# Route weights of a mixture of experts: repeated over partitions by transfers, in place of products with a 0/1 matrix

## The diff under test

The turned weights `rwT` are kept as one fp32 tile of 8 partitions x 1024 tokens. SyncE issues one transfer per expert, which reads the expert's row of `rwT` 64 times and writes it to 64 partitions of `own_weight`; two experts share a semaphore. VectorE multiplies by `own_weight` in SBUF and not by a PSUM bank. The banks set free make a ring of three for gate and up, with three buffers for silu. The shared chunk, which needs no weight, comes first in each half of the tokens, and its first step in the first batch element is issued before the weights are turned.

```diff
-            rwT = sb3("rwT", [E, 2, T], F32R)
+            rwT, own_weight = sb3("rwT", [E, T]), sb3("own_weight", [P, FC - 1, T])
...
-            STEPS = [(c, n) for n in range(2) for c in range(FC)]
+            STEPS = [(c, n) for n in range(2) for c in (FC - 1, *range(FC - 1))]
...
-            step_banks = [(6, 2, 3), (7, 4, 5)]
+            step_banks = [(2, 3), (4, 5), (6, 7)]
...
+            def spread_weights(sp, b):
+
+                sp.wait_ge(s_rwTs, 2 * b + 2)
+                if b:
+                    sp.wait_ge(s_hid, NS)
+                for e in range(E):
+                    half = (e % 2) * F
+                    sp.dma_start(own_weight[half:half + F, e // 2, :],
+                                 rwT[e:e + 1, :].unsqueeze(1).to_broadcast([1, F, T])).then_inc(s_ow[e // 2], 16)
...
-                    for n in range(2):
-                        dve.wait_ge(s_rwTs, 2 * b + n + 1)
-                        cols = slice(n * TB, (n + 1) * TB)
-                        nc.vector.tensor_tensor(rwT[:, 1, cols], bank[4 + n][0:E, :], rwT[:, 0, cols].bitcast(F32),
-                                                ALU.subtract).then_inc(s_rlo3, 1)
...
-                        link(nc.vector.tensor_tensor(sil[:, i % 2, :], bank[up][:, :], sil[:, i % 2, :], ALU.mult))
-                        nc.vector.tensor_tensor(dst, bank[weight][:, :], sil[:, i % 2, :], ALU.mult).then_inc(s_hid, 1)
+                        link(nc.vector.tensor_tensor(sil[:, m % 3, :], bank[up][:, :], sil[:, m % 3, :], ALU.mult))
+                        dve.wait_ge(s_ow[c], 32 * (b + 1))
+                        nc.vector.tensor_tensor(dst, own_weight[:, c, n * TB:(n + 1) * TB], sil[:, m % 3, :],
+                                                ALU.mult).then_inc(s_hid, 1)
...
                     if b:
                         down(b - 1, 0, 2)
+                    else:
+                        gate_up(0, 0)
...
-                    if i >= 2:
-                        pe.wait_ge(s_hid, NS * b + i - 1)
-                    weight, gate, up = step_banks[i % 2]
+                    if i == 0 and b:
+                        pe.wait_ge(s_fin, 2 * b)
+                    elif i == 1:
+                        pe.wait_ge(s_rwTs, 2 * b + 2)
+                    elif i == 2:
+                        pe.wait_ge(s_phq, 2 * b + 2)
+                    elif i >= 3:
+                        pe.wait_ge(s_hid, NS * b + i - 2)
+                    gate, up = step_banks[i % 3]
...
-                    if c < FC - 1:
-                        for x in range(2):
-                            nc.tensor.matmul(bank[weight][:, :], pick_r[:, c, :], rwT[:, x, cols], start=x == 0, stop=x == 1)
```

More of the change, by code:

```diff
@@ L113, in build @@
         w_gr, w_ur = sb("w_gr", [P, 2, FC, P], F32R), sb("w_ur", [P, 2, FC, P], F32R)
-        pick_r = sb("pick_r", [E, FC - 1, P], F32R)
         s_wr = sem("expert_weight_parts")
@@ L117, in build @@
         ebias, below = sb("ebias", [P, E]), sb("below_sb", [P, E, E])
-        pick = sb("pick_sb", [E, FC - 1, P])
         spread_sb = sb("spread_sb", [P, BT, P])
@@ L190, in _ @@
                                  (ebias[:, :], a["ebias"].rearrange("(o n) -> o n", o=1).to_broadcast([P, E])),
-                                 (below[:, :, :], a["below"]), (pick[:, :, :], a["pick"]),
+                                 (below[:, :, :], a["below"]),
                                  (spread_sb[:, :, :], a["spread"]),
@@ L632, in _ @@
                     stage(0, r)
-                pool.wait_ge(s_w, 16 * (8 + 2 * E + 4))
+                pool.wait_ge(s_w, 16 * (7 + 2 * E + 4))
                 for n, (dst, src) in enumerate(((w_gr, w_g), (w_ur, w_u))):
@@ L638, in _ @@
                     pool.tensor_tensor(dst[:, 1, :, :], src[:, :, :], dst[:, 0, :, :].bitcast(F32), ALU.subtract).then_inc(s_wr, 1)
-                pool.tensor_copy(pick_r[:, :, :], pick[:, :, :]).then_inc(s_wr, 1)
                 def clear_later(u, k, j):
@@ L715, in _ @@
                 nc.vector.memset(causal_sb[:, 0:TB - P], 0.0).then_inc(s_set, 1)
-                dve.wait_ge(s_w, 16 * (8 + 2 * E + 4))
+                dve.wait_ge(s_w, 16 * (7 + 2 * E + 4))
                 nc.vector.tensor_copy(causal_sb[:, TB - P:TB], later[:, :]).then_inc(s_set, 1)
@@ L863, in _ @@
                 pe.wait_ge(s_set, 3)
-                pe.wait_ge(s_w, 16 * (8 + 2 * E + 4))
+                pe.wait_ge(s_w, 16 * (7 + 2 * E + 4))
                 for i in range(NC):
@@ L916, in build @@
             kvs = sb3("kvs", [P, D + 1])
-            sil, hid = sb3("sil", [P, 2, TB]), sb3("hid", [P, FC, T])
+            sil, hid = sb3("sil", [P, 3, TB]), sb3("hid", [P, FC, T])
             z = sb3("z", [P, BT])
-            s_rlo3 = sem("rwT_lo")
+            s_ow = [sem(f"own_weight_in{c}") for c in range(FC - 1)]
             s_lg, s_sh, s_e, s_rw, s_rwT, s_rwTs = (sem("logits"), sem("shifted"), sem("weights_exp"), sem("route_weights"),
@@ L943, in _ @@
                 ov = out.rearrange("b (t p) d -> b p t d", p=P)
+                for b in range(B):
+                    spread_weights(sp, b)
                 for b in range(B):
@@ L976, in features @@
                         nc.scalar.activation(posq[:, n, :], negq[:, n, :], ACT.Exp).then_inc(s_eq, 1)
+                    if b:
+                        for o in s_ow:
+                            act.wait_ge(o, 32)
                     for n in range(2):
                         act.wait_ge(s_rwT, 2 * b + n + 1)
-                        nc.scalar.activation(rwT[:, 0, n * TB:(n + 1) * TB], bank[4 + n][0:E, :], ACT.Copy).then_inc(s_rwTs, 1)
+                        nc.scalar.activation(rwT[:, n * TB:(n + 1) * TB], bank[4 + n][0:E, :], ACT.Copy).then_inc(s_rwTs, 1)
                     act.wait_ge(s_KV, b + 1)
@@ L985, in silu @@
                     act.wait_ge(s_gu, m + 1)
-                    if m >= 2:
-                        act.wait_ge(s_hid, m - 1)
-                    nc.scalar.activation(sil[:, i % 2, :], bank[step_banks[i % 2][1]][:, :], ACT.Silu).then_inc(s_sil, 1)
+                    if m >= 3:
+                        act.wait_ge(s_hid, m - 2)
+                    nc.scalar.activation(sil[:, m % 3, :], bank[step_banks[i % 3][0]][:, :], ACT.Silu).then_inc(s_sil, 1)
                 features(0)
@@ L1054, in hidden @@
                     dst = hid[:, c, n * TB:(n + 1) * TB]
-                    weight, _, up = step_banks[i % 2]
-                    dve.wait_ge(s_sil, NS * b + i + 1)
+                    m = NS * b + i
+                    up = step_banks[i % 3][1]
+                    dve.wait_ge(s_sil, m + 1)
                     if c == FC - 1:
-                        nc.vector.tensor_tensor(dst, bank[up][:, :], sil[:, i % 2, :], ALU.mult).then_inc(s_hid, 1)
+                        nc.vector.tensor_tensor(dst, bank[up][:, :], sil[:, m % 3, :], ALU.mult).then_inc(s_hid, 1)
                     else:
-                        link(nc.vector.tensor_tensor(sil[:, i % 2, :], bank[up][:, :], sil[:, i % 2, :], ALU.mult))
-                        nc.vector.tensor_tensor(dst, bank[weight][:, :], sil[:, i % 2, :], ALU.mult).then_inc(s_hid, 1)
+                        link(nc.vector.tensor_tensor(sil[:, m % 3, :], bank[up][:, :], sil[:, m % 3, :], ALU.mult))
+                        dve.wait_ge(s_ow[c], 32 * (b + 1))
+                        nc.vector.tensor_tensor(dst, own_weight[:, c, n * TB:(n + 1) * TB], sil[:, m % 3, :],
+                                                ALU.mult).then_inc(s_hid, 1)
                 def linear(b, g):
@@ L1180, in down @@
                     ins.then_inc(s_dn, 1)
-                pe.wait_ge(s_wr, 5)
+                pe.wait_ge(s_wr, 4)
                 features(0)
                 for i in range(NS):
-                    gate_up(0, i)
+                    if i:
+                        gate_up(0, i)
                     if i < len(VT):
```

## What the kernel has to compute

```python
# xn: layer norm of x; both parts are added to x
qkv = xn @ W; q, k, v = split(qkv, 3)
q, k = elu(q) + 1, elu(k) + 1
KV = einsum('bld,blh->bhd', k, v); Z = 1 / (einsum('bld,bd->bl', q, k.sum(1)) + EPS)
attn = einsum('bld,bhd,bl->blh', q, KV, Z)

# experts: E = 8, K = 2, F = 64, shared expert FS = 128
top_v, top_i = top_k(xf @ Wr + expert_bias, K)
rw = zeros(T, E) with softmax(top_v) at top_i
h = silu(einsum('td,edf->tef', xf, Wg)) * einsum('td,edf->tef', xf, Wu)
out = einsum('te,ted->td', rw, einsum('tef,efd->ted', h, Wd))
out += (silu(xf @ Sg) * (xf @ Su)) @ Sd
```

## The kernel as it stood

| | |
|---|---|
| time, median of 3 runs | 527.25 us (525.6 to 529.85) |
| the profiled execution's own time | 529.39 us |
| its span | 527.7 us, mean granted clock 0.873 |
| TensorE busy | 449.5 us (85%) |
| VectorE busy | 379.0 us (72%) |
| ScalarE busy | 238.1 us (45%) |
| transfers | 69.69 MB, mean 132 GB/s |

### One profiled run, no edit

How to read it: one execution, slowest core, us unless ns; L and a number is a source line. 1 busy time by engine, 2 the same in 40 slices (tenths; PEclk the granted TensorE clock), 3 DMA queues, 4 the chain that set the end, 5 groups by cost and what they waited for, 6 DMA issues and landing times. The chain is left out here.

```text
span 527.7 us, 7016 instructions
## 1 busy us (share of the span) xinstructions
PE 449.5 (85%) x2280; PEld 255.2 (48%) x2280; DVE 379.0 (72%) x1090; ACT 238.1 (45%) x339; POOL 125.5 (24%) x195
## 2 busy tenths in 40 slices
PE   0977899603949999999999999999997779879996
PEld 0632235202525555555555555554552556468764
DVE  4688997523953888888888888888888468576642
ACT  1323333210006666767666676766678241333210
POOL 0247766622001221222222122224232010000000
PEclk9999755555556999999999999999999789979999
DMA  8618999569970766667776666783011300000001
GB/s 208 148 61 267 310 329 315 192 191 212 198 121 2 183 134 160 156 143 182 191 170 137 163 155 146 187 212 109 22 42 41 96 15 1 0 1 21 21 1 40
DMA packets 38260, 69.69 MB, mean 132 GB/s; under 512 B 7688, under 2 KB 14600, under 8 KB 38224
## 3 DMA queue, kind: packets, MB, share of 16 engines
q1 hardware_dynamic: 37648, 68.87, 50.4%
q10 hardware_dynamic: 576, 0.38, 0.3%
HBM read 38.49 MB, written 30.41 MB: 131 GB/s over the span
## 5 line engine op out<-in xcount | busy, mean ns | idle before, releaser
L676 ACT ACTIVATE probs<-st_ps 128x1024 f32<-128x1024 f32 x192 | 151.0, 828 | 111.4 <-PE st_ps L836 110.3
L817 PE MATMUL bank<-k_st,q_st 120*128 120x512 f32 (+3 forms) x384 | 137.9, 414 | 26.5 <-DMA k_st<-k_parts 25.4
L728 DVE CUSTOM_DVE_ANT_0 masked_sb<-bank,causal_sb 128x256 f32<-128x256 f32 (+3 forms) x256 | 117.9, 485 | 44.0 <-PE bank L817 43.5
L817 PEld LDWEIGHTS bank<-k_st,q_st 120*128 120x128 f32 x384 | 74.2, 203 | 109.9 <-DVE mx_part L728 46.3
L836 PE MATMUL st_ps<-q_st,k_st 122*128 122x512 f32 (+3 forms) x384 | 109.2, 370 | 11.1 <-DMA q_st<-nmax 7.3
L732 DVE TENSOR_REDUCE mx_part<-bank 128x1 f32<-128x512 f32 x128 | 87.5, 684 | 12.1 <-PE bank L817 11.9
L648 POOL TENSOR_SCALAR_AFFINE_SELECT probs<-probs 128x256 f32<-128x256 f32 (+1 forms) x128 | 55.0, 450 | 162.0 <-ACT probs L676 162.0
L857 PE MATMUL bank<-probs,v_st 128*16 128x512 f32 (+3 forms) x768 | 88.2, 509 | 0.0
L836 PEld LDWEIGHTS st_ps<-q_st,k_st 122*128 122x128 f32 x384 | 63.9, 195 | 23.9 <-ACT probs L676 11.1
L273 ACT ACTIVATE rhi<-rot 128x1024 fp32r<-128x1024 f32 x16 | 16.9, 1057 | 53.4 <-POOL rot L245 53.4
L243 POOL TENSOR_TENSOR rot<-prod 128x512 f32<-128x512 f32 x16 | 28.5, 1780 | 33.2 <-DVE prod L348 33.0
(11 more groups left out here) (161 smaller groups left out, 461.2 us busy)
## 6 DMA issues: line engine op xcount, KB each, us to landing
q_st<-q_parts SPq DMA_DIRECT2D x16, 640.0 KB
k_st<-k_parts SPq DMA_DIRECT2D x16, 640.0 KB
attended<-av SPq DMA_DIRECT2D x32, 256.0 KB, 5.7
k_parts<-rhi SPq DMA_DIRECT2D x16, 256.0 KB, 3.3
k_parts<-rlo SPq DMA_DIRECT2D x16, 256.0 KB, 3.4
q_parts<-rhi SPq DMA_DIRECT2D x16, 256.0 KB, 3.2
q_parts<-rlo SPq DMA_DIRECT2D x16, 256.0 KB, 3.2
q_st<-q_parts SPq DMA_DIRECT2D x16, 256.0 KB
```

The lines of the kernel that those rows point to most:

```text
L676: nc.scalar.activation(probs[:, m % NPT, :, 0:w], st_ps[m % 2][:, :, 0:w], ACT.Exp, scale=SCALE).then_inc(s_ex, 1)
L728: nc.vector.tensor_tensor_reduce(out=masked[:, m % SRING, 0:n], in0=ps[:, 0:n], in1=causal_sb[:, TB - n:TB], scale=1.0, scalar=NEG, op0=AL ...
L817: nc.tensor.matmul(s_ps[e % SRING][:, 0:n], q_st[0:SR, k % RING, h, t * P:(t + 1) * P], k_st[0:SR, k % RING, h, c * TB:c * TB + n], start= ...
```

## A guess before measuring

Transfers of the route weights bound the kernel: first weights copied by 432 us, last landing 514, second logits 530, copied by 545, last landing 627, end 642. It predicted 640 us, range 516 to 680.

## On the chip

The kernel now needs 20.8% more time.

The kernel takes 638.52 us (636.9 to 639.25, four runs) beside 528.18 us before in the same comparison: ratio 1.2083, interval 1.2041 to 1.2126, 110 us slower. The profiled execution took 638.5 us, its span is 636.7 us, the mean granted clock 0.799.

What follows compares the result with a forecast made beforehand.

Steps and rivals of the forecast that it cites:

- one engine's share of 20.6 GB/s: DMA rate for repeated reads of one row: the best slice's 329 GB/s over 16 engines, 20.6 GB/s for one.
- The 10 us for a transfer: Each 256 KB weight transfer: an estimate of 10 us between two bounds, 80 us for eight.
- the bounds of 6.4 and 12.7 us: Time of one weight transfer: 12.7 us if reads of the row are served one at a time, 6.4 if two.
- weights copied, first element: First batch element: weights turned at 429.7 us and copied by 432 us.
- eight transfers to the last landing: Each batch element's eight weight transfers: 80 us plus 2 us to land; last landings at 514 and 627 us.
- last landing to the second element's logits: After 514 us, half the tokens' steps, residual, norm and turn take about 16 us; logits start near 530.
- logits to weights copied: Second element: weights turned 13.3 us after its logits start near 530 us, and copied by 545 us.
- last landing to the end of the span: From 627 us: hidden steps 7 us, last down product 4.75 us, sum and store 3.5 us; end at 642.
- 2 us to land: Added after each element's eight transfers: 2 us, as a row of 8 KB needs 2.2 us.
- The hidden steps behind the last landing: Second element, after its last transfer lands at 627 us: seven us of hidden steps before the last down product.
- The other side: Weight transfers at the full 329 GB/s: 2 MB land in 6.4 us, kernel 518 us; faster by over 1%: 0.22.

## Review

### Why the prediction was right, and where two of its terms were off

**Main cause.** Each of the new transfers, one per expert and batch element, reads one 4 KB row of one SBUF partition 64 times, and such reads moved 27.3 GB/s, 9.59 us for 256 KB, although the mean busy share of the 16 DMA engines was over 0.9. Eight of them took 76 to 77 us for each batch element, and VectorE waited 123.3 us for them in all. With the transfers left out the kernel took 517.9 us; with the same transfers reading the row from HBM it took 519.9 us, at 229 to 238 GB/s; with transfers inside SBUF that read 64 partitions once, 518.0 us; with half of the repeats, 567.7 us at 4.78 us a transfer.

**The forecast.** It said 640 us, by a sum of 642; the kernel took 638.5. Its mechanism, that repeated reads of one partition run far below the full rate and VectorE then waits for the weights, is what the runs show. That the reads are served one or two at a time, each at one engine's share of 20.6 GB/s, is not shown: the measured 27.3 GB/s is 1.3 such shares. The 10 us for a transfer was a pick between the bounds of 6.4 and 12.7 us, which over sixteen transfers lie 101 us apart; that the pick came within half a microsecond of 9.59 us is in part luck. The Trainium skill, SBUF — State Buffer, Door 1: The DMA port swizzle, gives 27.6 GB/s for a transfer of 1 MiB over partitions 0 to 3; the trace agrees, with 27.3 GB/s. Two terms missed and offset each other, so the nearness of the total, 638.5 beside 640 us, is luck as well:

| step | forecast | measured |
|---|---|---|
| weights copied, first element | 432 us | 428.9 us |
| eight transfers to the last landing | 82 us | 76.35 us |
| last landing to the second element's logits | 16 us | 15.0 us |
| logits to weights copied | 15 us | 16.95 us |
| eight transfers to the last landing | 82 us | 76.9 us |
| last landing to the end of the span | 15.3 us | 22.5 us |
| end | 642 us | 636.7 us (span) |

The first line depends on the stages before, whose end differs between executions: the first transfer was issued at 427.1 us in the run that read 64 partitions once and at 433.3 us in the run with half of the repeats.

- The transfer was taken as 10 us, and 2 us to land on top of eight. It measured 9.5 to 9.6 us with the landing in it, so the two series were oversized by 10.7 us together.
- The hidden steps behind the last landing were taken as 7 us and took 14.1 (614.28 to 628.35). The 7 us is the time of VectorE's ten products of 0.69 us back to back, so the failing step is that TensorE would have gate and up ready for all of them. The ring holds three steps, so the rest were still to be made: 1.65 and 1.28 us for one step, then the down product of the first half of the tokens, 5.50 us, ahead of the next two. VectorE stood idle for 1.72 us and then for 5.48 us. Part of this is the clock: TensorE had idled 14.76 us for the last weights, and from 614 to 620 us its granted clock was 0.50, the lower of its two levels (1.2 GHz), then 1.00. The next step's gate and up, at 1.00, took 0.70 and 0.71 us, and the same down product took 4.46 us at 1.00 with the row in HBM; by these, the lower clock is some 2 to 3 of the 7 us, as an estimate.

**The other side.** The prediction also priced the case that repeated reads run at the full rate and the weights land just ahead of need, at 518 us. That case is what the kernel does with the row in HBM (519.9 us) or without transfers (517.9 us), beside 528.8 us for the kernel before in the same comparison. So the idea of the change is worth 9 to 11 us, and the read from one partition costs 119 to 121 us on top.

**What stays open.** Why such reads stop at 27.3 GB/s is not shown by a run. Whether the limit belongs to the single partition or to a group that includes its neighbours was not tried, nor whether it needs the same bytes to be read again or holds for different bytes of one partition, nor whether rows kept in partitions far apart would be read side by side. Whether the price is one of bytes or of reads is open too, as every read was a row of 4 KB.

### What to carry to other kernels

Before copying one SBUF row to many partitions by a transfer, count each copy as a read of that row: here such reads moved 27.3 GB/s, while the DMA engines showed as busy. Read the GB/s beside the DMA share; here a share of over 0.9 at 27 GB/s came from reading one source over and over. A store of 32 KB to HBM ahead of each batch element's copies took this kernel from 638.5 to 519.9 us.

### What the runs showed of the hardware that was not expected

Reading the same 4 KB row of HBM 64 times was not slow at all: 229 to 242 GB/s over the stretches of 2 us between 429 and 435 us, close to the 243 GB/s from 64 different SBUF partitions.

With products taken off TensorE, its clock was lower in places. With the row in HBM, TensorE was busy for 1.31 of the 4 us from 433 to 437 us and idled 2.69 us before the products that spread the reciprocals over the heads. The granted clock stood at 0.50, the lower of its two levels (1.2 GHz), as they ran; the kernel before had 1.00 there. The stretches, first with the row in HBM, then of the kernel before (columns as above):

```profile
437.00:439.00 2.00, 2.00 (x11) 2.00 (x11) 1.13 (x2) 0.00 (x0) 0.00 (x0) 0.50 0.32 70
```

```profile
445.00:449.00 4.00, 3.44 (x24) 3.16 (x25) 3.17 (x6) 0.55 (x1) 0.00 (x0) 1.00 0.01 2
```

The lines of the timeline, in the same order (start us, us, engine, operation, count, idle before):

```profile
436.37 3.79 PE L521 MATMUL bank<-den,spread_sb 128*128 128x128 f32 x16 [2.69 <-DVE res L1087]
```

```profile
445.56 2.05 PE L523 MATMUL bank<-den,spread_sb 128*128 128x128 f32 x16 [0.65 <-DVE res L1072]
```

The same sixteen products took 3.79 us and not 2.05, 1.74 us that were given back. How much of the difference between the gain of 9 to 11 us and the dropped products' 11.8 us the clock explains is not shown.
